# A closing convolution fed from two shifted tiles, and a deformable stage written out without engine loops, its transfers in small pieces

### What is the reference?

```python
def reference(x, ...):                       # _gn: normalisation over 16 groups of 2 channels
    x = x + _L0_conv_ref(_gn(x), ...)        # spectral convolution
    x = x + _L1_conv_ref(_gn(x), ...)        # graph convolution
    x = x + _L2_conv_ref(_gn(x), ...)        # deformable convolution, below
    x = x + _L3_conv_ref(_gn(x), L3_conv_freq_weight)
    return x

def _L2_conv_ref(x, ...):
    out_standard = conv2d(x, conv_w, conv_b, padding=1)
    offset_x, offset_y = offset_branch(x, ...), offset_branch(x, ...)   # 9 offsets a pixel each
    out_x = dsc_axis(x, offset_x, dscx_w, 'x')    # 9 linear interpolations along a line, weighted
    out_y = dsc_axis(x, offset_y, dscy_w, 'y')    # the same along columns
    out = conv2d(concatenate([out_standard, out_x, out_y], axis=1), fus_w, None, padding=0)
    return relu(batchnorm(out, fus_bn_g, fus_bn_b))

def _L3_conv_ref(x, freq_weight):
    kern = _equivariant_kernel(freq_weight)       # 32 x 32 x 3 x 3
    return conv_general_dilated(x, kern, (1, 1), [(1, 1), (1, 1)])
```

### What does the change do?

The closing stage keeps two normalised copies of the image: XA as it is, written by VectorE, and XB, in which two of the four residues are moved by one group of lines, written by ScalarE from the statistics. Each chunk of 512 pixels is now 12 matmuls of 128 x 32 weights (three tap columns x four residues, each into its own 32 output partitions), in place of three of 128 x 128 and two of 96 x 32; the copies of neighbour lines are gone. The statistics of the next image come later in TensorE's and VectorE's order.

The deformable stage is written out for all eight images. Images, plain sums, turned results are moved in 8 to 16 pieces, each issued past a given step. Normalising moves from VectorE to ScalarE. TensorE turns after a step's second spreading, not ahead of it. At the begin, the constant rows come from memory instead of a fill by GpSimd, and the first spreadings stand ahead of the sums of lines.

```diff
-        XN = s.sb("xn", [P, 2, J + 2, W + 2])
-        HA, HB = (s.sb(n, [96, 2, HJ * W]) for n in ("ha", "hb"))
+        XA = s.sb("xa", [P, 2, J, W + 2])
+        XB = s.sb("xb", [P, 2, J + 1, W + 2])
...
             @block.gpsimd
             def _(g):
-                g.memset(XN[:], 0.0).then_inc(set_, 1)
...
+                g.memset(XA[:], 0.0).then_inc(set_, 1)
+                g.memset(XB[:], 0.0).then_inc(set_, 1)
...
-                        a.activation(HB[32 * x:32 * x + 32, e].rearrange("c (j w) -> c j w", w=W),
-                                     XN[0:32, b % 2, HJ * e + 2:HJ * e + 2 + HJ, x:x + W], ACT.Copy).then_inc(below, 1)
+                def shifted(b):
+                    if b == 0:
+                        a.wait_ge(set_, 2)
+                    a.wait_ge(steps, ST * (b + 1))
+                    if b >= 2:
+                        a.wait_ge(conv, NC * (b - 1))
+                    for r, j in ((slice(0, 64), 0), (slice(64, 128), 1)):
+                        a.activation(XB[r, b % 2, j:j + J, 1:W + 1], X[r, b % 3].rearrange("p (j w) -> p j w", w=W), ACT.Identity,
...
-                activate(1)
-                halo(0, 0)
-                halo(0, 1)
+                shifted(0)
                 for b in range(B):
+                    send(b, 0)
                     if b + 1 < B:
                         root(b + 1)
-                    send(b, 0)
-                    if b + 2 < B:
-                        a.wait_ge(added, b + 1)
-                        activate(b + 2)
                     send(b, 1)
                     if b + 1 < B:
-                        halo(b + 1, 0)
+                        shifted(b + 1)
+                    if b + 2 < B:
+                        activate(b + 2)
...
+                    v.tensor_scalar(XA[:, b % 2, :, 1:W + 1], X[:, b % 3].rearrange("p (j w) -> p j w", w=W),
                                     nm[:, b % 2, 0:1], nm[:, b % 2, 1:2], ALU.subtract, ALU.mult).then_inc(normed, 1)
...
+                    for c in (1, 2, 3):
+                        result(b, c)
                     if more:
                         mean(b + 1)
-                    result(b, 2)
+                    result(b, 4)
                     if more:
                         variance(b + 1)
-                        normalise(b + 1, 0)
-                        normalise(b + 1, 1)
-                    for c in range(3, NC):
+                        normalise(b + 1)
+                    for c in range(5, NC):
                         result(b, c)
...
-                    for x in range(2):
-                        pe.matmul(bank[:], wt["L4"][:, x, :], XN[:, b % 2, 1 + j:5 + j, x:x + W], start=(x == 0), stop=False)
-                    if c % 4 == 0:
-                        pe.wait_ge(above, 6 * b + 3 * e + 3)
-                        pe.wait_ge(below, 6 * b + 3 * e + 3)
-                    r = slice(512 * (c % 4), 512 * (c % 4) + 512)
-                    pe.matmul(bank[0:32, :], wt["LA"][:], HA[:, e, r], start=False, stop=False)
-                    pe.matmul(bank[96:128, :], wt["LB"][:], HB[:, e, r], start=False, stop=False)
-                    pe.matmul(bank[:], wt["L4"][:, 2, :], XN[:, b % 2, 1 + j:5 + j, 2:2 + W], start=False, stop=True).then_inc(conv, 1)
...
+                    for x in range(3):
+                        for q in (1, 2, 3, 0):
+                            if q == 3 and x == 0 and c == 0:
+                                pe.wait_ge(moved, 2 * b + 2)
+                            r = slice(32 * q, 32 * q + 32)
+                            t, k = ((XB, j), (XA, j), (XA, j), (XB, j + 1))[q]
+                            mm = pe.matmul(bank[r, :], wt["L4"][:, x, r], t[:, b % 2, k:k + 4, x:x + W], start=(x == 0), stop=(x == 2))
+                    mm.then_inc(conv, 1)
...
-                        if b + 1 < B and c == 0:
+                        if b + 1 < B and c == 3:
                             means(b + 1)
-                        if b + 1 < B and c == 1:
+                        if b + 1 < B and c == 4:
                             variances(b + 1)
...
+                    for y in range(3):
+                        t = (q - y + 1) % 4
+                        v.tensor_copy(wt["L4"][r, :, 32 * t:32 * t + 32], taps[r, y])
...
-                for k in (1, 2):
-                    image(2 * i + k, k % 2, True)
-            image(B - 1, (B - 1) % 2, False)
+        def images_in_turn(image):
+            for b in range(B):
+                image(b, b % 2, b + 1 < B)
 
...
-                def load_image(b, a):
-                    for q in range(4):
-                        sp.dma_start(X[a][32 * q:32 * q + 32].rearrange("c (j w) -> c j w", w=W), one(images[a], b)[q]).then_inc(x_in[a], 16)
+                def load_image(b, a, p):
+                    q, e = p % 4, p // 4
+                    sp.dma_start(X[a][32 * q:32 * q + 32, 8 * e * W:8 * (e + 1) * W].rearrange("c (j w) -> c j w", w=W),
+                                 images[a][b][q][:, 8 * e:8 * e + 8]).then_inc(x_in[a], 16)
...
+                def load_plain(b, par, c):
+                    r = slice(SC * c * W, SC * (c + 1) * W)
+                    sp.dma_start(U[:, par].rearrange("p j w -> p (j w)")[:, r], up[b][:, r]).then_inc(u_in, 16)
+
+                def put_turned(b, p):
+                    sp.dma_start(uy[b].rearrange("o h w -> h o w")[:, 4 * p:4 * p + 4],
+                                 YB[:, 4 * W * p:4 * W * (p + 1)].rearrange("p (o w) -> p o w", w=W)).then_inc(uy_out, 16)
+
...
+                    for m in range(1, LINES + 1):
+                        spread_past(b, m)
+                        if b > 0 and m <= 8:
+                            if m == 1:
+                                sp.wait_ge(z_full, ST * b)
+                            for p in (2 * m - 2, 2 * m - 1):
+                                load_image(b, 1, p)
...
+                        c, t = divmod(m - 9, 2)
+                        if t == 0 and 0 <= c < NCH:
+                            load_plain(b, par, c)
...
+                    for m in range(LINES + 1, ST + 1):
+                        spread_past(b, m)
+                        p = 2 * (m - LINES - 1)
+                        if more and p < 16:
+                            if p == 0:
+                                sp.wait_ge(z_full, ST * b + LINES)
+                            load_image(b + 1, 0, p)
+                            load_image(b + 1, 0, p + 1)
...
+                        if more:
+                            put = [m - LINES - 4]
+                            get = [(m - LINES - 15) // 2] if m % 2 else []
+                        else:
+                            put = range(8) if m == LINES + 4 else []
+                            get = range(8) if m == LINES + 8 else []
+                        for p in put:
+                            if 0 <= p < 8:
+                                put_turned(b, p)
...
+                        for p in get:
+                            if 0 <= p < 8:
+                                get_turned(b, p)
...
-                with sp.Fori(0, 1) as b:
-                    load_image(b, 0)
-                    for c in range(NI):
-                        load_offsets(b, 0, c)
-                    load_image(b, 1)
-                images_in_turn(sp, image)
+                    sp.dma_start(IX[32 * g:32 * g + 2, :], line.rearrange("(a q) p -> a (q p)", a=2)).then_inc(lined, 16)
+                load_offsets(0, 0, 0)
+                for p in range(16):
+                    load_image(0, 0, p)
+                for c in range(1, NI):
+                    load_offsets(0, 0, c)
+                for p in range(16):
+                    load_image(0, 1, p)
+                images_in_turn(image)
...
+                            act.wait_ge(shift, 2)
+                        act.wait_ge(x_in[a], 256 * (b + 1))
+                    xp = X[a][:, 512 * p:512 * p + 512]
+                    act.activation(xp, xp, ACT.Identity, bias=NB[:, b:b + 1],
+                                   scale=GS[:, 1, b:b + 1]).then_inc(xn, 1)
+
                 def image(b, par, more):
                     for m in range(ST):
...
-                images_in_turn(act, image)
+                        if 10 <= j < 18 and (more or a == 0):
+                            normalise(*((b, 1) if a == 0 else (b + 1, 0)), j - 10)
+
+                for i in range(3):
+                    distances(0, 0, i)
+                normalise(0, 0, 0)
+                read_z(0, 0)
+                ahead_of(0, 1)
+                for p in range(1, 8):
+                    normalise(0, 0, p)
+                images_in_turn(image)
 
...
+                            near(*ahead(b, m, 2), 1)
                         if 1 <= m <= LINES:
                             keep(b, m - 1)
-                        if more or m + 2 < ST:
-                            near(*ahead(b, m, 2), 1)
...
-                            if 10 <= j < 18:
```

(164 more changed lines are left out.)

48 lines of the change are left out of this document (12 added, 36 removed).

### Where does the old version spend its time?

The page is one execution under the profiler, slowest core; times in us unless marked ns, Lnnn a source line. Parts: engine busy times, 40 slices in busy tenths (PEclk is TensorE's granted clock), DMA queues, the critical chain, the costliest instruction groups (busy, mean ns, idle before and its releaser), DMA issues. The chain is left out here.

```text
span 4794.0 us, 149995 instructions
## 1 busy us (share of the span) xinstructions
PE 3845.9 (80%) x58786; PEld 2247.2 (47%) x58786; DVE 2727.2 (57%) x5226; ACT 2636.6 (55%) x2855; POOL 2628.0 (55%) x1899
## 2 busy tenths in 40 slices
PE   7765558336999855399999998999989999995688
PEld 5665445232333322255555555555555555553222
DVE  4303646443333334387777777678777787775443
ACT  5500114231222244388778787788878878885332
POOL 0001200011000023499999999999989999997332
PEclk9956669658999977699999999999999999998798
DMA  3365659998777656411232212321223102222753
GB/s 97 72 125 141 190 123 261 266 303 204 215 217 213 182 185 198 79 43 26 58 66 50 55 25 57 65 49 36 49 55 68 46 29 58 54 48 77 162 136 67
DMA packets 663416, 533.27 MB, mean 111 GB/s; under 512 B 34431, under 2 KB 595711, under 8 KB 653855
## 3 DMA queue, kind: packets, MB, share of 16 engines
q1 hardware_dynamic: 544262, 386.05, 33.7%
q10 hardware_dynamic: 108560, 105.02, 7.1%
q0 software_dynamic: 9984, 33.56, 2.1%
HBM read 338.35 MB, written 186.16 MB: 109 GB/s over the span
## 5 line engine op out<-in xcount | busy, mean ns | idle before, releaser
L1576 POOL TENSOR_SCALAR df_t<-df_t 128x1536 f32<-128x1536 f32 x1536 | 2224.7, 1485 | 136.8 <-ACT df_t L1620 114.2
L1793 PE MATMUL df_o<-df_t,df_zs 128*32 128x128 f32 x36864 | 1375.0, 283 | 66.9 <-issue 55.0
L1649 DVE TENSOR_SCALAR df_t<-df_d 128x512 int32<-128x512 int32 x1536 | 1060.5, 690 | 431.2 <-PE df_d L1745 415.4
L1620 ACT ACTIVATE df_t<-df_a 128x1024 f32<-128x1024 f32 x1024 | 1050.0, 1025 | 331.1 <-PE df_a L1745 286.9
L1793 PEld LDWEIGHTS df_o<-df_t,df_zs 128*32 128x32 f32 x36864 | 942.1, 112 | 532.6 <-issue 453.9
L1745 PE MATMUL df_d<-df_ix,net_sel 11*128 11x512 bf16 x1536 | 605.3, 394 | 55.0 <-DVE df_t L1649 45.2
L1620 ACT ACTIVATE df_t<-df_z 128x1024 f32<-128x1024 f32 x512 | 524.8, 1025 | 166.6 <-PE df_z L1745 148.2
L1624 ACT ACTIVATE df_zs<-df_z 128x864 f32<-128x864 f32 x512 | 453.4, 885 | 1.5 <-PE df_z L1771 1.5
L1771 PE MATMUL df_z<-net_Z,df_x 32*128 32x288 f32 x4096 | 409.9, 458 | 0.1
L1745 PE MATMUL df_a<-df_ix,net_sel 11*128 11x512 bf16 x2048 | 406.3, 393 | 0.6 <-DVE df_s L1688 0.5
L1093 POOL CAST of_parts<-of_t_o 128x512 bf16<-128x512 f32 x64 | 39.8, 623 | 649.6 <-ACT of_t_o L1063 649.5
(11 more groups left out here) (231 smaller groups left out, 5001.8 us busy)
## 6 DMA issues: line engine op xcount, KB each, us to landing
gc_x<-x SPq DMA_DIRECT2D x240, 128.0 KB, 4.9
dc_x<-x SPq DMA_DIRECT2D x240, 128.0 KB, 3.2
dc_xt<-x_2t SPq DMA_DIRECT2D x240, 128.0 KB, 4.7
fw_x<-in_x SPq DMA_DIRECT2D x32, 512.0 KB, 6.3
iv_x<-in_x SPq DMA_DIRECT2D x64, 256.0 KB, 4.8
x<-iv_x POOLq DMA_DIRECT2D x64, 256.0 KB, 5.0
y<-gc_o ACTq DMA_DIRECT2D x64, 256.0 KB, 5.8
r_y<-y SPq DMA_DIRECT2D x8, 2048.0 KB, 14.2
```

The costliest lines, as they stand in the source:

```text
L1576: g.tensor_scalar(t, t, 1.0, 0.0, ALU.min, ALU.max).then_inc(hat_p, 1)
L1620: act.activation(T[:, m % 2, 3 * i:3 * i + 2], src, ACT.Abs).then_inc(a_read, 1)
L1649: v.tensor_scalar(T[:, m % 2, 3 * i + 2].bitcast(I32), ps_d[:].bitcast(I32), 0x7fffffff, None, ALU.bitwise_and).then_inc(d_read, 1)
L1793: mm = pe.matmul(ps_o[32 * q:32 * q + 32, 0:P], Zs[:, m % 2, q, 32 * k:32 * k + 32], T[:, m % 2, 3 * i + x, P * q:P * q + P], start=(k == ...
```

### How long did it take before?

| | us |
|---|---|
| median of three runs (4765.66 to 4795.29) | 4784.35 |
| the profiled execution / its span | 4795.68 / 4794.0 |
| deformable stage: last matmul of the stage ahead of it to its last results | about 1930 to 4400 |
| of that, TensorE, ScalarE and VectorE wait at its begin, longest single waits | 69.9, 66.7, 52.2 |
| GpSimd's weight operations there (1536), busy | 2224.7 |
| GpSimd's additions of the two halves (64), about 1.28 each | 82 |
| closing stage: first load issued to the end | 4408.65 to 4794 |
| VectorE busy in it: additions, results, statistics, normalisation | 44.5, 44.2, 38.7, 20.8 |
| ScalarE there: one activation of 128 x 4096 | 3.80 |
| memory traffic in 4420 to 4480 (transfer engines busy 89%) | 203 GB/s |

### What was expected?

It took transfers and TensorE to bound the closing stage and GpSimd's weights to pace the deformable stage; 4784 - 105 (closing stage) - 40 (begin) - 15 (other idle time) = 4624 us, range 4560 to 4705.

### What happened to the run time?

Change in run time: -5.2%.

The changed kernel takes 4538.96 us (median, 4534.85 to 4541.18) against 4783.94 us: a ratio of 0.9478, interval 0.946 to 0.9497, so 245 us less. The two profiled executions differ by 260.8 us (4794.0 and 4533.2), which divide as follows; the marks are the last store of offsets issued, the first and last matmul that applies weights, and the first load of the closing stage.

The account below looks back on a forecast made before the run.

Parts of the forecast that it names:

- the closing stage: Last stage of the kernel: 13 us less on each of eight images, about 105 us.
- the begin of the deformable stage: Deformable stage's start: without the fill and with spreadings ahead of the sums, about 40 us go; the image's load remains.
- all its other idle time: Deformable stage after its begin: pacing, the moved turn and the lighter VectorE may return 15 us.
- the 2.6 to 3.3 forecast: Closing stage: time in us of one chunk of twelve matmuls, taking a matmul at 0.86 us and overlapping.
- Moving the statistics to later chunks: Closing stage: statistics behind the fourth and fifth chunk, so TensorE convolves during the 12 us it stood still.
- The forecast of 29 us an image: Closing stage: an image falls from 42.4 to about 29 us, bound by transfers and TensorE.
- half of GpSimd's 137 us of idle time: Deformable stage: this half was placed at the begin, where TensorE waits 69.9 us for the sums of lines.
- The price that the prediction feared from ScalarE's added normalising: Deformable stage: ScalarE's added normalising could take about as much in its steps as the 15 us returned.
- The way to slower: Closing stage: twelve matmuls do not overlap, 10.3 us a chunk, about 5060 us in all; slower by over 1%: 0.05.

### Why was the prediction wrong?

**The main cause.** The kernel is 245 us faster (4539 in place of 4784), by two stages of about the same weight: the closing stage is 110 us shorter in the profiled executions, and the stretch of the deformable stage in which weights are applied 127 us. In the latter GpSimd's 1.43 us from one weight operation to the next is the floor, and the change took away what was lost above it: by that pace 126.6 us before, about none after. The forecast was 160 us: 105 for the closing stage, 40 for the begin of the deformable stage and 15 for all its other idle time.

**Closing stage: right in its sum, not in its bound.** 105 us were forecast, 110 came. The groups of four matmuls with 32 outputs do overlap: a chunk of twelve takes 2.6 us, at the lower end of the 2.6 to 3.3 forecast. Moving the statistics to later chunks works as forecast: with the statistics back behind the first chunks the kernel took 4597 us, so their place is worth 58 us, and TensorE's waits for them rise from 19.6 to 73.6 us. But the bound was named wrongly: it is not transfers, and TensorE only in part. An image takes 30.4 us with 208 GB/s of traffic and also with 86 GB/s; its chain goes over one chunk of 5.2 us at a granted clock of 0.50, behind a wait for the statistics, and then over ScalarE's sends, copy and activation and VectorE's addition and statistics. That the forecast of 29 us an image, made from transfers and TensorE, came so near is luck.

**The step that failed: the idle time behind the begin.** The prediction gave it 15 us; the change returned 127 us. Three things were wrong in that term.

It put half of GpSimd's 137 us of idle time down to the begin, from TensorE's wait of 69.9 us there. GpSimd's own longest wait there was 32.8 us, and 100 of its 137 us lay between the first and the last weights applied. Of what it then had left it gave pacing, the moved turn and the lighter VectorE 15 us together, without a reason from the waits. And the engine loops had no term at all. Each kind of loss had a cause that the change removes:

- VectorE's normalising was the largest: put back on VectorE, the kernel took 4598 us, 59 us more. One such operation of 128 x 512 took 7.83 us, until GpSimd ran dry, where ScalarE takes 0.81 us. Where the operation was let in between two of GpSimd's, GpSimd lost 0.17 us. The price that the prediction feared from ScalarE's added normalising did not come: GpSimd had no gap left.
- The engine loop: the kernel before, with its images written out and nothing else changed, took 4751 us, 35 us less. At a jump back TensorE stood still for 9.2 us and GpSimd for 8.0 us; two such jumps are 16 us, and the rest of the 35 us is not located.
- Large transfers: put back whole, the kernel took 4565 us, 26 us more, and TensorE's idle times of 1.5 to 3.8 us came back, each ending 1.4 to 1.75 us after a block of instructions landed. Cut into pieces but issued at once, it took 4537 us: the size costs time, the lack of pacing none that could be measured.
- The moved turn of the column half's results: put back, 4547 us, no difference that could be measured.

59 + 35 + 26 = 120 us, close to the 127 us of the trace. By GpSimd's gaps in their traces the three are 70, 37 and 34 us, 141 in all; they were taken from different kernels and need not add.

**Begin of the deformable stage: right in kind, too large.** 40 us were forecast, about 16 came (63.6 to 47.8 us from the last store of offsets to the first weights applied). The fill and the sums no longer stand ahead of the spreading, but TensorE's first spreading now waits 37.4 us, until the offsets have landed, and then 10.5 us for the normalised image.

**The way to slower** (the twelve matmuls of a chunk one after another, 10.3 us a chunk) did not occur.

### What carries over to other kernels?

When one engine sets the pace, count its operations times their undisturbed pace, and take the stretch less that sum as what is to be had; then find each kind of gap in the timeline, and ask of each whether the change removes it, before dividing idle time by guess. Where GpSimd must run without a break, give operations such as the normalising here (VectorE's tensor_scalar of 128 x 512 from SBUF to SBUF) to another engine: ScalarE did them in 0.81 us each, and the kernel gained 59 us. Try cutting transfers of 512 KB and more into pieces where TensorE runs through much code (26 us here), and put statistics of the next tile behind the chunk at which they are ready (58 us here).

### What did the runs show of the hardware that was not expected?

- Beside large transfers TensorE stood still with nothing that it visibly waited for, each time until 1.3 to 1.75 us after a 16 KB block of instructions had landed, as if it had run out of them: 16 idle times of 1.5 to 3.8 us with transfers of 512 KB to 2 MB, 6 with the same bytes in pieces of 128 and 256 KB, none when the pieces are spread over the steps. That the instruction blocks queue behind the data is a guess; the trace shows when the blocks land, not where they waited.
- After a stall of 3.5 us the granted clock was 0.57 over the next 4 us, and 24 matmuls took 1.51 in place of 0.86 us.
- A VectorE operation of 0.54 us waited through five GpSimd operations in a row, 7.83 us, and was let in only when GpSimd had nothing to do. 15 of 120 such operations ended so, each the first of its group of eight; 95 were let in between two of GpSimd's operations and cost GpSimd 0.17 us each.
